# Tuned three-layer perceptron kernel: eight seven-product pairs, two low parts by accumulating DMA

## The diff under test

The order of kinds goes from seven S pairs (4, 7, 10, 12, 14, 16, 17) to eight (4, 6, 8, 10, 12, 14, 16, 17). Pairs 7 and 13 get the new kind D: 24 matmuls as in P, but ScalarE writes `hi` and then `lo = -hi`, and a DMA started by GpSimd reads the pair once more from memory and adds it onto `lo`, tile by tile. ScalarE does these four instructions of the D pair between the plain high parts and the high parts of the sums of the S pair ahead of it. The sums are laid out anew, so that two additions of VectorE become one (five instructions, not six) and the low part of the sums is one instruction of 2560 columns, not 1536 and 1024; it waits for both high parts. The parameters and biases are loaded behind the last pair instead of ahead of pair 4. What is left out below is the same renaming elsewhere.

```diff
 
-KINDS = "PPPPSPPSPPSPSPSPSSPP"
+KINDS = "PPPPSPSDSPSPSDSPSSPP"
 FINAL_PAIRS = 1
...
-SC, SA, SB, SD, D1, D3, D2, D4 = columns(P, P, P, P, 512, 512, 512, 512)
+SC, D1, SB, D2, SA, D3, SD, D4 = columns(P, 512, P, 512, P, 512, P, 512)
 
 PLAIN = (A11, slice(B11.start, B21.stop))
-SUMS = (slice(0, D3.stop), slice(D2.start, D4.stop))
...
-    def tiles_split(p, t):
+
+    def tiles_hi(p, t):
+        return TC * (KINDS[EARLY:p].count("P") + KINDS[EARLY:p].count("D")) + t + 1
+
+    def tiles_lo(p, t):
         return TC * KINDS[EARLY:p].count("P") + t + 1
+
+    def tiles_by_dma(p, t):
+        return TC * KINDS[EARLY:p].count("D") + t + 1
...
-            sp.dma_start(par[:, :], params).then_inc(params_loaded, 16)
...
-                    sp.wait_ge(lo_ready, tiles_split(p - RAW_SLOTS, TC - 1))
+                    sp.wait_ge(lo_ready, tiles_lo(p - RAW_SLOTS, TC - 1))
+                elif KINDS[p - RAW_SLOTS] == "D":
+                    sp.wait_ge(minus_hi, tiles_by_dma(p - RAW_SLOTS, TC - 1))
                 else:
                     sp.wait_ge(plain_lo, 2 * strassen.index(p - RAW_SLOTS) + 2)
                 sp.dma_start(raw[s][:, :], pair_dram[p]).then_inc(pair_loaded[s], 16)
+
+            sp.dma_start(par[:, :], params).then_inc(params_loaded, 16)
...
+            def wait_for_pair(p):
+                if p >= RAW_SLOTS:
+                    act.wait_ge(pair_loaded[p % RAW_SLOTS], loads(p))
+                if slots_free_at[p]:
+                    act.wait_ge(pairs_used, slots_free_at[p])
+
+            def negated_too(p):
+                wait_for_pair(p)
+                r, s = p % RAW_SLOTS, part_slots[p][0]
+                for t in range(TC):
+                    high_part(s, r, at(t, ALL), hi_ready)
+                    act.activation(lo[s][:, at(t, ALL)], raw[r][:, at(t, ALL)], ACT.Copy, scale=-1.0).then_inc(minus_hi, 1)
+
             for p in range(EARLY, pairs):
                 r = p % RAW_SLOTS
-                if p >= RAW_SLOTS:
-                    act.wait_ge(pair_loaded[r], loads(p))
-                if slots_free_at[p]:
-                    act.wait_ge(pairs_used, slots_free_at[p])
                 if KINDS[p] == "P":
+                    wait_for_pair(p)
                     for t in range(TC):
                         if p < RAW_SLOTS:
                             act.wait_ge(tile_loaded[p * TC + t - 1], 16)
                         high_part(part_slots[p][0], r, at(t, ALL), hi_ready)
-                else:
+                elif KINDS[p] == "S":
+                    wait_for_pair(p)
                     plain, summed = part_slots[p]
-                    made = 6 * strassen.index(p)
+                    made = 5 * strassen.index(p)
                     for cols in PLAIN:
                         high_part(plain, r, cols, plain_hi)
+
+                    if KINDS[p + 1] == "D":
+                        negated_too(p + 1)
+                    act.wait_ge(sums_made, made + 3)
+                    act.activation(hi[summed][:, 0:D2.stop], sums[:, 0:D2.stop], ACT.Copy).then_inc(sums_hi, 1)
                     act.wait_ge(sums_made, made + 5)
-                    act.activation(hi[summed][:, SUMS[0]], sums[:, SUMS[0]], ACT.Copy).then_inc(sums_hi, 1)
-                    act.wait_ge(sums_made, made + 6)
-                    act.activation(hi[summed][:, SUMS[1]], sums[:, SUMS[1]], ACT.Copy).then_inc(sums_hi, 1)
+                    act.activation(hi[summed][:, D2.stop:D4.stop], sums[:, D2.stop:D4.stop], ACT.Copy).then_inc(sums_hi, 1)
...
                         low_part(part_slots[p][0], r, slice(0, pair_width), lo_ready, TC)
-                else:
+                elif KINDS[p] == "S":
                     plain, summed = part_slots[p]
                     k = strassen.index(p)
-                    made = 6 * k
+                    made = 5 * k
                     x = raw[r]
                     by_tile = x[:, :].rearrange("p (t n) -> p t n", t=TC)
                     apart = B22.start - B11.start
                     b11_b22 = x[:, B11.start:B11.start + 2 * apart].rearrange("p (u v) -> p u v", u=2)[:, :, 0:batch]
                     b12_twice = x[:, B12].rearrange("p (u v) -> p u v", u=1).broadcast_to([P, 2, batch])
                     if k:
-                        dve.wait_ge(sums_lo, 2 * k)
+                        dve.wait_ge(sums_lo, k)
                     dve.wait_ge(pair_loaded[r], loads(p))
-                    dve.tensor_tensor(sums[:, SC.start:SA.stop].rearrange("p (u v) -> p u v", u=2),
-                                      x[:, A11.start:A21.stop].rearrange("p (u v) -> p u v", u=2),
+                    by_half = sums[:, :].rearrange("p (u v) -> p u v", u=2)
+                    dve.tensor_tensor(by_half[:, :, SC], x[:, A11.start:A21.stop].rearrange("p (u v) -> p u v", u=2),
                                       by_tile[:, :, A21], ALU.subtract).then_inc(sums_made, 1)
-                    dve.tensor_tensor(sums[:, D1.start:D3.stop].rearrange("p (u v) -> p u v", u=2), b11_b22,
-                                      b12_twice, ALU.add).then_inc(sums_made, 1)
-                    dve.wait_ge(sums_made, made + 1)
-                    dve.tensor_tensor(sums[:, SB], x[:, A11], sums[:, SA], ALU.subtract).then_inc(sums_made, 1)
+                    dve.tensor_tensor(by_half[:, :, D1], b11_b22, b12_twice, ALU.add).then_inc(sums_made, 1)
                     dve.wait_ge(sums_made, made + 2)
-                    dve.tensor_tensor(sums[:, D2], sums[:, D1], x[:, B22], ALU.add).then_inc(sums_made, 1)
+                    dve.tensor_tensor(sums[:, SB.start:D2.stop], sums[:, SC.start:D1.stop], x[:, A22.start:B22.stop],
+                                      ALU.add).then_inc(sums_made, 1)
                     dve.wait_ge(sums_made, made + 3)
                     dve.tensor_tensor(sums[:, SD], x[:, A12], sums[:, SB], ALU.subtract).then_inc(sums_made, 1)
-                    dve.wait_ge(sums_made, made + 4)
                     dve.tensor_tensor(sums[:, D4], sums[:, D2], x[:, B21], ALU.add).then_inc(sums_made, 1)
 
                     if slots_free_at[p]:
@@ -297,12 +319,9 @@
                     dve.wait_ge(plain_hi, 2 * k + 2)
                     for cols in PLAIN:
                         low_part(plain, r, cols, plain_lo)
-                    dve.wait_ge(sums_made, made + 6)
-                    dve.wait_ge(sums_hi, 2 * k + 1)
-                    dve.tensor_tensor(lo[summed][:, SUMS[0]], sums[:, SUMS[0]], hi[summed][:, SUMS[0]].bitcast(F32),
-                                      ALU.subtract).then_inc(sums_lo, 1)
+                    dve.wait_ge(sums_made, made + 5)
                     dve.wait_ge(sums_hi, 2 * k + 2)
-                    dve.tensor_tensor(lo[summed][:, SUMS[1]], sums[:, SUMS[1]], hi[summed][:, SUMS[1]].bitcast(F32),
+                    dve.tensor_tensor(lo[summed][:, :], sums[:, :], hi[summed][:, :].bitcast(F32),
                                       ALU.subtract).then_inc(sums_lo, 1)
...
+        @block.gpsimd
+        def _(pool):
+            for p in range(EARLY, pairs):
+                if KINDS[p] == "D":
+                    for t in range(TC):
+                        if "D" in KINDS[:p]:
+                            pool.wait_ge(lo_by_dma[t], 16 * KINDS[:p].count("D"))
+                        pool.wait_ge(minus_hi, tiles_by_dma(p, t))
+                        pool.dma_start(lo[part_slots[p][0]][:, at(t, ALL)], pair_dram[p, :, at(t, ALL)].bitcast(F32R),
+                                       accum_op=ALU.add).then_inc(lo_by_dma[t], 16)
...
-            def tile(p, t, stop=False):
-                pe.wait_ge(hi_ready, tiles_split(p, t))
+            def tile(p, t):
+                pe.wait_ge(hi_ready, tiles_hi(p, t))
                 for b in WHITE_BLOCKS + BLACK_BLOCKS:
                     product(b, hi, hi, p, t)
-                pe.wait_ge(lo_ready, tiles_split(p, t))
+                if KINDS[p] == "D":
+                    pe.wait_ge(lo_by_dma[t], 16 * (KINDS[:p].count("D") + 1))
+                else:
+                    pe.wait_ge(lo_ready, tiles_lo(p, t))
...
-                pe.wait_ge(sums_lo, 2 * k + 2)
+                pe.wait_ge(sums_lo, k + 1)
```

More of the change, by code:

```diff
@@ L140, in build @@
         lo_ready = sem("lo_ready")
+        minus_hi = sem("minus_hi")
+        lo_by_dma = [sem(f"lo_by_dma{t}") for t in range(TC)]
         plain_hi = sem("plain_hi")
@@ L175, in _ @@
                 sp.dma_start(raw[p][:, at(t, ALL)], pair_dram[p, :, at(t, ALL)]).then_inc(tile_loaded[n - 1], 16)
-            sp.dma_start(par[:, :], params).then_inc(params_loaded, 16)
-            sp.dma_start(h1_bias[:, :], bias_rows[0, 0:P].rearrange("(p c) -> p c", c=1)).then_inc(biases_loaded, 16)
-            sp.dma_start(h2_bias[:, :], bias_rows[0, P:2 * P].rearrange("(p c) -> p c", c=1)).then_inc(biases_loaded, 16)
-            sp.dma_start(y_bias[:, :], bias_rows[0, 2 * P:2 * P + quarters].rearrange("(p c) -> p c", c=1)).then_inc(biases_loaded, 16)
             for p in range(RAW_SLOTS, pairs):
```

(22 more changed lines are left out.)

## What the kernel has to compute

```python
# white, black (512, 5120); w_in (256, 5120); w_h1 (32, 512); w_h2 (32, 32); w_out (1, 32); all float32
x = clip(concatenate([white @ w_in.T + b_in, black @ w_in.T + b_in], axis=1), 0, 1)
x = clip(x @ w_h1.T + b_h1, 0, 1)
x = clip(x @ w_h2.T + b_h2, 0, 1)
return x @ w_out.T + b_out
```

## The kernel as it stood

| what | value |
|---|---|
| time, median of 3 runs | 118.4 us (118.39 to 118.5) |
| profiled execution: own time / span | 117.82 us / 116.0 us |
| TensorE matmul busy | 111.0 us (96%), 531 instructions |
| VectorE busy | 103.2 us (89%), 115 instructions |
| ScalarE busy | 63.1 us (54%), 61 instructions |
| GpSimd busy | 0.2 us, 4 instructions |
| granted TensorE clock | full in all 40 slices |
| DMA | 26.44 MB, mean 228 GB/s |

### One profiled run, no edit

How to read it: one execution, slowest core, us unless ns; L and a number is a source line. 1 busy time by engine, 2 the same in 40 slices (tenths; PEclk the granted TensorE clock), 3 DMA queues, 4 the chain that set the end, 5 groups by cost and what they waited for, 6 DMA issues and landing times.

```text
span 116.0 us, 1355 instructions
## 1 busy us (share of the span) xinstructions
PE 111.0 (96%) x531; PEld 91.1 (79%) x531; DVE 103.2 (89%) x115; ACT 63.1 (54%) x61; POOL 0.2 (0%) x4
## 2 busy tenths in 40 slices
PE   7999999997999999999999999999999998999981
PEld 7888888885888888888888888888888876888850
DVE  0567896899999999999999999999999999999742
ACT  4459871699912998069609931990490697200000
POOL 0000000000000000000000000000000000000000
PEclk9999999999999999999999999999999999999999
DMA  3999999999779694895948567583920000000000
GB/s 61 419 392 417 418 354 431 427 424 434 335 229 420 261 328 147 339 427 184 388 98 357 169 282 215 245 286 166 339 113 0 0 0 0 0 0 6 0 0 1
DMA packets 4198, 26.44 MB, mean 228 GB/s; under 512 B 732, under 2 KB 992, under 8 KB 2144
## 3 DMA queue, kind: packets, MB, share of 16 engines
q1 hardware_dynamic: 4048, 26.22, 58.9%
q10 hardware_dynamic: 144, 0.13, 0.3%
HBM read 26.35 MB, written 0.00 MB: 227 GB/s over the span
## 4 chain that ended last, share of the span: by engine, by line
DVE 56%; PE 14%; DMA 14%; issue 12%; ACT 1%; SPq 1%; DVEq 0%
DVE lo L239 22%; DMA raw<-features 14%; DVE lo L302 10%; PE x_acc L351 9%; DVE sums L284 7%; DVE lo L305 5%; DVE sums L293 4%; DVE sums L289 4%; DVE sums L281 2%; PE q L390 2%; DVE sums L287 1%; PE x_acc L390 1%; PE q L460 1%; ACT hi L200 1%; SPq L172 1%
## 5 line engine op out<-in xcount | busy, mean ns | idle before, releaser
L239 DVE TENSOR_TENSOR lo<-raw,hi 128x2560 fp32r<-128x2560 f32 (+6 forms) x37 | 53.1, 1468 | 2.5 <-ACT hi L200 2.2
L200 ACT ACTIVATE hi<-raw 128x1280 fp32r<-128x1280 f32 (+5 forms) x45 | 44.8, 1054 | 7.8 <-DMA raw<-features 7.8
L351 PE MATMUL x_acc<-lo,hi 128*128 128x512 f32 x104 | 33.3, 389 | 0.0
L351 PE MATMUL x_acc<-hi 128*128 128x512 f32 (+1 forms) x106 | 30.4, 388 | 0.1
L351 PE MATMUL x_acc<-hi,lo 128*128 128x512 f32 x104 | 30.1, 389 | 0.0
L229 ACT ACTIVATE hi<-sums 128x1536 fp32r<-128x1536 f32 x7 | 10.4, 1492 | 26.5 <-DVE sums L291 26.5
L351 PEld LDWEIGHTS x_acc<-hi 128*128 128x128 f32 x106 | 19.9, 190 | 4.4 <-DVE hi L243 0.4
L351 PEld LDWEIGHTS x_acc<-lo,hi 128*128 128x128 f32 x104 | 19.5, 188 | 4.1
L351 PEld LDWEIGHTS x_acc<-hi,lo 128*128 128x128 f32 x104 | 19.4, 188 | 4.0
L302 DVE TENSOR_TENSOR lo<-sums,hi 128x1536 fp32r<-128x1536 f32 x7 | 12.3, 1750 | 0.0
L390 PE MATMUL q<-hi 128*128 128x512 f32 x28 | 8.8, 395 | 1.3 <-DVE lo L305 1.3
(11 more groups left out here) (34 smaller groups left out, 51.9 us busy)
## 6 DMA issues: line engine op xcount, KB each, us to landing
raw<-features SPq DMA_DIRECT2D x16, 1280.0 KB, 5.6
raw<-features SPq DMA_DIRECT2D x7, 640.0 KB, 8.6
raw<-features SPq DMA_DIRECT2D x2, 256.0 KB, 3.5
par<-params SPq DMA_DIRECT2D x1, 131.0 KB, 11.8
raw<-features ACTq DMA_DIRECT2D x1, 128.0 KB, 3.6
h_bias<-bias_rows SPq DMA_DIRECT2D x2, 0.5 KB
y_bias<-bias_rows SPq DMA_DIRECT2D x1, 0.0 KB
out<-y SPq DMA_DIRECT2D x1, 2.0 KB
```

The source lines that it names most:

```text
L200: act.activation(hi[s][:, cols], raw[r][:, cols], ACT.Copy).then_inc(signal, 1)
L239: dve.tensor_tensor(lo[s][:, cols], raw[r][:, cols], hi[s][:, cols].bitcast(F32), ALU.subtract).then_inc(signal, n)
L351: return pe.matmul(x_acc[b][:, cols], w_part[s][:, at(t, slice(half * P, (half + 1) * P))], x_part[s][:, at(t, x_cols)], start=start, stop ...
```

## A guess before measuring

TensorE and VectorE were taken to run almost level from pair 4 to 17, both reaching pair 17 at about 96.2 us against 96.51, 0.3 to 0.4 us gained: 118.0 us, range 117.0 to 119.6.

## Timing with the edit

New time over old: 1.0092, so slower.

| | before | changed |
|---|---|---|
| time, median of 9 runs | 118.40 us (118.05 to 119.31) | 119.63 us (118.98 to 120.01) |
| ratio, 95% interval | 1 | 1.0092 (1.0061 to 1.0123) |
| profiled execution: own time / span | 117.82 / 116.0 us | 118.98 / 117.2 us |
| VectorE busy | 103.2 us | 103.8 us |
| ScalarE busy | 63.1 us | 69.9 us |

The change makes the kernel about 1.1 us slower by the ratio, 1.2 by the medians. Slow runs of the kernel before, over 1.5% above its fastest, are left out of all ratios and medians.

What follows compares the result with a forecast made beforehand.

Steps and rivals of the forecast that it cites:

- The sums of pair 4 are ready earlier by the late parameters: Pair 4: later parameters bring it in by perhaps 0.4 us and its sums by 0.6, to about 28.4 us.
- TensorE waits at pair 6: Pair 6: ScalarE does pair 7 first; low part ready at 40.2 us, TensorE at 38.8, so 1.4 us idle.
- 246 matmuls lead TensorE to pair 17: TensorE, pair 6 to 17: 246 matmuls bring it there at about 96.2 us, VectorE at much the same moment.
- VectorE takes 7.9 us for an S pair: VectorE, pair 4 to 17: three plain pairs out, one S pair of about 7.9 us in, some 1.3 us less.
- the sign of the result: Whole kernel: faster by over 0.2% at 0.53, within 0.2% at 0.17, slower by over 0.2% at 0.30.
- The accumulating DMAs are hidden: Pair 7's start near 32.4 and 35 us, TensorE needs them after 44; pair 13 has similar room.
- the way to the other side: Strongest way to slower: pair 7 or the accumulated low parts arrive later; two microseconds make it 119.9 us.
- Each microsecond of such a delay goes straight into the end: Late landing of pair 7 or the accumulated low parts: each microsecond lengthens the end; two make it 119.9 us.

## Review

### Why the prediction was wrong

The prediction was 118.0 us, faster; measured were 119.63 against 118.40 us, ratio 1.0092. The slowdown has two causes, and both reach the end over VectorE, in its stretch from the start of pair 4 to the end of pair 17:

- VectorE's own work there grew by about 1.0 us instead of shrinking by 1.3, mostly by a fused addition that directly follows its source.
- The accumulating DMAs land too late. TensorE waits for them, ScalarE then gets a slot of parts late, and VectorE stood 0.5 to 1.0 us idle for ScalarE.

With the DMA waits taken away (the addition sent to a buffer that nobody reads) the kernel took 118.75 us, with the fused addition split 119.06, with both 117.89.

The traces tie this together. In all eight profiles TensorE starts the last 15 matmuls of pair 17 between 0.14 and 0.15 us after VectorE has finished the low part of the sums (97.69 after 97.54 us in the changed kernel, 96.51 after 96.37 before), and the execution's own time is 21.26 to 21.34 us more than this start. So VectorE was last each time, and what counts is when pair 4 lands and how long VectorE takes from there. The stretch was 77.18 us in the changed kernel and 75.49 before; pair 4 began 0.51 us earlier. That makes 1.18 us, and the profiled executions differ by 1.16. Without a wait for the DMAs the stretch was 76.54, 1.05 more than before; the other 0.64 us came from the DMAs, and 1.15 us in a second profile of the changed kernel, which had a stretch of 77.69.

The steps of the prediction, one by one:

- **The sums of pair 4 are ready earlier by the late parameters, at 28.4 us (before, 29.04).** 28.65 in the profile; pair 4 begins at 20.28, not 20.79 us. Right in kind, though this landing varies by itself: 20.23 to 21.17 us over the profiles with late parameters, 20.79 and 21.54 with early ones. Its share in the time was not measured alone.
- **TensorE waits at pair 6, because ScalarE does pair 7 first: last 15 matmuls at 40.2 us, 1.4 us idle.** 39.71, with 0.6 to 1.0 us of idle time, so a little better than forecast. Pair 7 landed at 29.5 us, where 30 had been assumed without a source.
- **From there 246 matmuls lead TensorE to pair 17 at 96.2 us.** At the 0.229 us each that the prediction gives, it is 96.5, no earlier than before; 96.2 needs the 0.227 of the last 48. The slip didn't decide the outcome, as VectorE came last: with the DMA waits taken away TensorE had covered these 246 early enough to stand idle for 1.35 us.
- **VectorE takes 7.9 us for an S pair (seven-product pair) in the new form, and its stretch is 1.3 us shorter.** This step failed, and the sign of the result with it. The prediction counted instructions. What it missed is that the fused addition reads what the instruction just ahead of it wrote, and the next one reads the fused one's result. An instruction that waits for its predecessor starts 0.03 us after its end (at 41.19 after 41.16 us); one that doesn't starts 0.08 us before it. Each such place costs about 0.12 us. In the old order each addition's source was two instructions back, so none was exposed. Two places cost 0.24 us a pair, the two instructions saved give 0.12 back: 8.14 us, not 7.9. The sum: three plain pairs of 2.74 us out and one S pair of 8.14 in give -0.1; 0.11 more in each of seven S pairs +0.8; two more places where VectorE goes from one S pair straight to the next and waits for the instruction just ahead (8.25 instead of 8.14 us), +0.2; a tenth at pair 6. Together 1.0, as measured. With both edits the stretch was still 75.60 us, with 0.39 us of idle time at pair 6 for ScalarE, which has pair 7 to do first: the 1.3 us weren't there even without the cost of the fused addition. Split again into two additions whose sources are two back, an S pair took 7.96 us; and the new sums alone in the old kernel made the stretch 0.77 us longer, though its time (119.29 us, ratio 1.0023, 0.9986 to 1.006) doesn't by itself tell this from no difference.
- **The accumulating DMAs are hidden, as they start at 32.4 and 35 us and are needed after 44.** This failed too: the prediction set their cost at nothing without a landing time. The second tile of pair 7 was issued at 34.62 us and landed 13.07 us later; TensorE's weight loads stood idle for 1.17 us, and for 0.95 at pair 13. The cause is the adding: as plain copies (which leave the raw values for low parts) the same transfers landed in 6.2 to 6.8 us instead of 9.1 to 13.7, on a queue that took 6.6% of the DMA engines' time instead of 11.4%, and the kernel took 118.90 us. The prediction named late landing as the way to the other side, at 119.9 us, but gave it too little weight.
- **Each microsecond of such a delay goes straight into the end.** It didn't. With its 2.1 us of DMA waits TensorE was still ready for the rest of pair 17 at about 97.45 us (its last matmul start, 97.22, and 0.23), narrowly ahead of VectorE; in the second profile, with 1.66 us of DMA waits, it stood idle there for 0.9 us. What reached the end went another way: TensorE late in pair 9, ScalarE 0.69 to 1.19 us waiting for that slot for pair 13, the high parts of pair 12's sums behind pair 13 in ScalarE's order, VectorE idle for 0.5 to 1.0 us. Taking the waits away gave 0.9 us by the medians, 0.7 by the ratios.

What stays open: with both causes out the kernel was faster than before (ratio 0.9936, 0.9902 to 0.9969), some 0.6 us. That run left the additions of pairs 7 and 13 without effect, and a version that makes these low parts in time was not tried. Nor is it shown that the eighth S pair earns this: VectorE's stretch was 75.60 us there and 75.49 before, and its profile is ahead by pair 4's landing, 20.23 against 20.79 us. Later parameters without the other changes were not run. How far the two causes overlap isn't settled either: the single gains of 0.9 and 0.6 us and the joint one of 1.7 lie too close to a plain sum.

"VectorE: DVE Perf Modes" of the Trainium skill, section "The DRAIN you can't avoid", says of eight tensor copies that a semaphore after each costs nothing extra, and its section "Rules for kernel authors" advises to minimize the number of instructions, not of semaphores. Here this holds only for waits whose producer is two instructions back (next start 0.08 us before the end); where it is the one just ahead the trace shows 0.12 us each, and the measurement decides.

"DMA: Bandwidth & Descriptors" of the Trainium skill, section "Issuing engines are not separate DMA queues", says that DMAs started by any engine run on the same 16 DMA engines and interleave. The trace agrees: with the same order of pairs, the raw loads' median landing was 9.9 us beside GpSimd's adding DMAs and 7.3 us beside its plain copies.

### What to carry to other kernels

Before two instructions are fused on the engine that sets the pace, see whether the fused one now reads its direct predecessor's result: here a place of 0.12 us, twice a pair, outweighed two saved instructions. Work handed to another engine or to a DMA has to be priced there, at its own rate and with its queue. Find out which engine comes last at the end, by the gap between its last result and the start that needs it (here 0.15 us). A wait on another engine costs what it passes on to that one, as long as the other stays ahead: here TensorE's DMA waits of 2.1 and 1.7 us cost VectorE 0.6 and 1.1 us. A helper's work put ahead of the pace-setter's needs in one in-order queue turns any delay of its slot into a delay of the pace-setter.

### What the runs showed of the hardware

- A DMA that adds float32 onto SBUF took 11.4 to 11.9% of the 16 engines' span for 2.62 MB, the same transfer as a plain copy 6.6%. Both were started by GpSimd, whose own share was 0.86 us for an adding and 0.53 us for a plain one of 640 KB (the first of each took 1.00 and 0.66).
- On VectorE, in these additions, a wait for the instruction just ahead moves the next start from 0.08 us before that one's end to 0.03 us after it; a wait for the second last costs nothing that the trace shows.
- VectorE's pace was steady to some 0.01 us from run to run (an S pair of 8.14 us in both profiles of the changed kernel), while the landing of one and the same load (pair 4: VectorE starts on it at 20.27 to 21.17 us) differed by 0.9 us between profiles of kernels that don't differ up to there.
